# Sharing u and z between ScalarE and GpSimd at the two ends of a pipelined attention and mixture-of-experts kernel

### Which function is being tuned?

```python
x = x + conv_attention(layernorm_c(x))      # layernorm over the last axis, eps 1e-6
#   u = layernorm_c(x);  q,k,v = 1x1 convolutions of u;  softmax(q k^T) per head;  1x1 convolution;
#   layernorm over the last axis with gamma and beta
t = tokens(x)                               # 512 x 2048 tokens of 128
z = layernorm(t)                            # eps 1e-5
logits = z @ gate_w.T + gate_b              # 64 experts
probs = softmax(logits, axis=tokens); topv, topi = top_k(probs, 8)      # per image and expert
pooled[b,e] = sum_k topv * z[topi]
out = gelu([pooled, 1] @ w1[e]) ; out = [out, 1] @ w2[e]
t = t + scatter_add(topi, out * topv)
```

### Which lines change?

For the first 50 items (`SHARED`), ACT makes rows 0 and 1 of u and POOL rows 2 and 3, with a tensor_scalar of multiply and add for each row. A new semaphore `u_pool` counts POOL's halves, and all that wait for u wait for both. From z item 452 (`Z_ACT`, step 528) on, ACT makes z of three of every four items, one activation for each row, and POOL the fourth; `zn_act` counts ACT's items, and all that wait for z wait for both counts.

```diff
--- before.py
+++ after.py
@@ -49,6 +49,12 @@
 EQN = E // Q
 NG = E // 4
 SLOTS = NG + 7
+SHARED = NI + 18
+Z_ACT = 14 * NI + 4


 def program(nc, x, wq, bq, wk, bk, wv, wo, gamma, beta, gate_w, gate_b, w1, w2, out):
@@ -180,7 +186,7 @@
         s_setup_dve = sem("s_setup_dve")
         names = ("a_bn a_ln a_rstd a_nmu u_ready tru ut_ready gram g_copied a1 a1s att att_s "
                  "nmx pexp prs p_ready wp wps mt mt_ready my o_bn o_ln o_r scaled y gb "
-                 "z_bn z_ln z_r zn trz zt_ready lg lt_done seg_v seg_i seg_nm seg_exp "
+                 "z_bn z_ln z_r zn zn_act u_pool trz zt_ready lg lt_done seg_v seg_i seg_nm seg_exp "
                  "tick cand cross crossed xv t0 t1 t2 texp rsum tv").split()
         S = {n: sem("s_" + n) for n in names}
         s_tail = sem("s_tail"); s_prep = sem("s_prep"); s_bias = sem("s_bias")
@@ -226,6 +232,27 @@
             c, it = b
             base = 16 * (c // 2 + 1 + extra)
             return base if it is None else it * 16 + base
+        def shared(a, i):
+            return 2 if a[0] * NI + i < SHARED else 0
+        def wait_u(eng, a, i):
+            eng.wait_ge(S["u_ready"], cnt(a, NI, i + 1))
+            wait(eng, S["u_pool"], min(cnt(a, NI, i + 1), SHARED))
+        def on_act(a, i):
+            return a[0] * NI + i >= Z_ACT and i % 4 != 3
+        def wait_zn(eng, a, i):
+            n = cnt(a, NI, i + 1)
+            m = max(n - Z_ACT, 0)
+            m -= m // 4
+            wait(eng, S["zn"], n - m)
+            wait(eng, S["zn_act"], m)

         def bodies(eng, body):
             for c in range(LAST):
@@ -264,6 +291,7 @@
                         a, k = r

                         wait(sp, S["u_ready"], cnt(a, NI, IC * (k - XR + 1)))
+                        wait(sp, S["u_pool"], min(cnt(a, NI, IC * (k - XR + 1)), SHARED))
                         bv = val(a)
                         sp.dma_start(xa[:, k % XR:k % XR + 1, :],
                                      x_v[:, bass.ds(bv, 1), k * CW:(k + 1) * CW]).then_inc(s_x[k % XR], 16)
@@ -288,12 +316,12 @@
                              w2v[:, e:e + 1, :, :]).then_inc(s_w[slot // 4], 16)


-            sp.wait_ge(S["zn"], (NB - 1) * NI)
+            wait_zn(sp, (NB - 2, None), NI - 1)
             for k in range(NK):
                 sp.wait_ge(s_store[k], 16 * (NB // 2))
             for e in range(EQN):
                 weights(e)
-            sp.wait_ge(S["zn"], NB * NI)
+            wait_zn(sp, (NB - 1, None), NI - 1)
             for k in range(NK):
                 sp.wait_ge(s_store[NK + k], 16 * (NB // 2))
             sp.dma_start(b1s, w1[:, W, :]).then_inc(s_bias, 16)
@@ -352,9 +380,19 @@
                         pool.wait_ge(S["a_rstd"], cnt(a, NK, k + 1))

                         wait(pool, S["u_ready"], cnt(a, NI, IC * (k - 1)))
+                        wait(pool, S["u_pool"], min(cnt(a, NI, IC * (k - 1)), SHARED))
                         gp.tensor_tensor(nA[:, k % 2, :], stA[:, k % 2, :, 1], rA[:, k % 2, :], ALU.mult).then_inc(S["a_nmu"], 1)
                         pool.wait_ge(S["a_nmu"], cnt(a, 2 * NK, 2 * k + 1))
                         gp.tensor_scalar(nA[:, k % 2, :], nA[:, k % 2, :], -1.0, None, ALU.mult).then_inc(S["a_nmu"], 1)
+                    if (r := item(b, t, L_U)) and shared(*r):
+                        a, i = r
+                        k = i // IC
+                        pool.wait_ge(S["a_nmu"], cnt(a, 2 * NK, 2 * k + 2))
+                        for j in range(TI - shared(a, i), TI):
+                            h = i % IC * TI + j
+                            last = gp.tensor_scalar(utile(a, i, j), xa[:, k % XR, h * W:(h + 1) * W], rA[:, k % 2, h:h + 1],
+                                                    nA[:, k % 2, h:h + 1], ALU.mult, ALU.add)
+                        last.then_inc(S["u_pool"], 1)
                     if r := item(b, t, L_BETA):
                         a, i = r
                         pool.wait_ge(S["y"], cnt(a, NI, i + 1))
@@ -373,7 +411,7 @@
                         gp.dma_start(U[:, a[0] % 2, k:k + 1, :],
                                      x_v[:, bass.ds(bv, 1), k * CW:(k + 1) * CW],
                                      accum_op=ALU.add).then_inc(s_acc[a[0] % 2 * NK + k], 16)
-                    if r := item(b, t, L_ZN):
+                    if (r := item(b, t, L_ZN)) and not on_act(*r):
                         a, i = r
                         k = i // IC
                         pool.wait_ge(S["z_r"], cnt(a, NK, k + 1))
@@ -467,6 +505,7 @@
                         sc.activation(sA[:, :], stA[:, k % 2, :, 2], ACT.Ln, scale=1.0 / W, bias=eps[:, 0:1]).then_inc(S["a_ln"], 1)
                         act.wait_ge(S["a_ln"], cnt(a, NK, k + 1))
                         wait(act, S["a_nmu"], cnt(a, 2 * NK, 2 * (k - 1)))
+                        wait(act, S["u_pool"], min(cnt(a, NI, IC * (k - 1)), SHARED))
                         sc.activation(rA[:, k % 2, :], sA[:, :], ACT.Exp, scale=-0.5).then_inc(S["a_rstd"], 1)
                     if r := item(b, t, L_U):
                         a, i = r
@@ -475,7 +514,7 @@

                         wait(act, S["zn"], cnt(a, NI, i + 1 - 2 * NI))
                         wait(act, s_store[a[0] % 2 * NK + k], dma_uses(a, -1))
-                        for j in range(TI):
+                        for j in range(TI - shared(a, i)):
                             h = i % IC * TI + j
                             last = sc.activation(utile(a, i, j), xa[:, k % XR, h * W:(h + 1) * W], ACT.Identity,
                                                  scale=rA[:, k % 2, h:h + 1], bias=nA[:, k % 2, h:h + 1])
@@ -486,8 +525,21 @@
                         sc.activation(sZ[:, :], stZ[:, k % 2, :, 2], ACT.Ln, scale=1.0 / W, bias=eps[:, 2:3]).then_inc(S["z_ln"], 1)
                         act.wait_ge(S["z_ln"], cnt(a, NK, k + 1))

-                        wait(act, S["zn"], cnt(a, NI, IC * (k - 1)))
+                        if not (a[0] == 0 and k < 2):
+                            wait_zn(act, a if k else (a[0] - 1, None), IC * (k - 1) - 1 if k else NI - IC - 1)
                         sc.activation(rZ[:, k % 2, :], sZ[:, :], ACT.Exp, scale=-0.5).then_inc(S["z_r"], 1)
+                    if (r := item(b, t, L_ZN)) and on_act(*r):
+                        a, i = r
+                        k = i // IC
+                        act.wait_ge(S["z_r"], cnt(a, NK, k + 1))
+                        wait(act, S["trz"], cnt(a, NI, i - 1))
+                        o = i % IC * IW
+                        for j in range(TI):
+                            h = i % IC * TI + j
+                            last = sc.activation(zn[:, i % 2, j * W:(j + 1) * W], chunk(a, k)[:, o + j * W:o + (j + 1) * W],
+                                                 ACT.Identity, scale=rZ[:, k % 2, h:h + 1])
+                        last.then_inc(S["zn_act"], 1)
                     if r := item(b, t, L_EXP, SI):
                         a, s = r
                         act.wait_ge(S["seg_nm"], cnt(a, NS, s + 1))
@@ -635,14 +687,14 @@
                         last.then_inc(S["lg"], 1)
                     if r := item(b, t, L_TRU):
                         a, i = r
-                        pe.wait_ge(S["u_ready"], cnt(a, NI, i + 1))
+                        wait_u(pe, a, i)
                         wait(pe, S["ut_ready"], cnt(a, NI, i))
                         for j in range(TI):
                             last = te.transpose(T0[:, j * W:(j + 1) * W], utile(a, i, j), ident[:, :])
                         last.then_inc(S["tru"], 1)
                     if r := item(b, t, L_TRZ):
                         a, i = r
-                        pe.wait_ge(S["zn"], cnt(a, NI, i + 1))
+                        wait_zn(pe, a, i)
                         wait(pe, S["zt_ready"], cnt(a, NI, i))
                         for j in range(TI):
                             last = te.transpose(T1[:, j * W:(j + 1) * W], zn[:, i % 2, j * W:(j + 1) * W], ident[:, :])
```

### What does the profiler show before the change?

The page is one execution under the profiler, slowest core; times in us unless marked ns, Lnnn a source line. Parts: engine busy times, 40 slices in busy tenths (PEclk is TensorE's granted clock), DMA queues, the critical chain, the costliest instruction groups (busy, mean ns, idle before and its releaser), DMA issues.

```text
span 2258.4 us, 41478 instructions
## 1 busy us (share of the span) xinstructions
PE 1926.5 (85%) x11909; PEld 1286.4 (57%) x11909; DVE 1842.5 (82%) x4582; ACT 1853.2 (82%) x4711; POOL 1986.1 (88%) x2069
## 2 busy tenths in 40 slices
PE   4799999999999999999999999999999755455981
PEld 4666666666666666666666666666666422223551
DVE  4388899999999999999999999999999787622550
ACT  7999999999999999999999999999999544401220
POOL 1089999999999999999999999999999999672377
PEclk9999999999999999999999999999999999755795
DMA  4377888888888888888888888888886556813883
GB/s 157 123 220 221 223 216 226 212 233 209 225 215 226 218 225 222 224 224 222 223 221 221 223 221 222 224 222 222 223 220 175 150 147 152 233 48 94 233 184 32
DMA packets 111062, 447.86 MB, mean 198 GB/s; under 512 B 10576, under 2 KB 52405, under 8 KB 61685
## 3 DMA queue, kind: packets, MB, share of 16 engines
q1 hardware_dynamic: 81140, 302.61, 39.4%
q0 software_dynamic: 29696, 142.61, 35.4%
HBM read 306.78 MB, written 138.41 MB: 197 GB/s over the span
## 4 chain that ended last, share of the span: by engine, by line
POOL 48%; issue 17%; ACT 12%; PE 11%; DVE 7%; another core or an unknown queue 3%; DMA 1%; SPq 1%; POOLq 0%; ACTq 0%; DVEq 0%
POOL U L361 20%; POOL U L366 17%; ACT U L480 6%; POOL zn L382 5%; POOL U L373 3%; PE O L592 2%; PE G L659 2%; ACT UT L438 2%; POOL out_dram L416 1%; ACT zT L444 1%; PE T L648 1%; PE LT L634 1%; ACT LTS L453 1%; PE T L641 1%
## 5 line engine op out<-in xcount | busy, mean ns | idle before, releaser
L480 ACT ACTIVATE U<-xa,nA,rA 128x128 f32<-128x128 f32 x2048 | 837.2, 481 | 0.5 <-issue 0.5
L361 POOL TENSOR_TENSOR U<-U,bet 128x512 f32<-128x512 f32 x512 | 679.7, 1328 | 0.8
L659 PEld LDWEIGHTS G<-UT 128*128 128x128 f32 x4096 | 534.5, 192 | 230.4 <-issue 217.3
L382 POOL TENSOR_TENSOR zn<-U,rZ 128x512 f32<-128x512 f32 x512 | 586.2, 1145 | 17.6 <-PE T L648 13.9
L366 POOL TENSOR_TENSOR U<-U,rO 128x512 f32<-128x512 f32 x512 | 560.3, 1094 | 9.7 <-ACT rO L462 9.7
L659 PE MATMUL G<-UT 128*128 128x128 f32 x4096 | 541.7, 275 | 0.4 <-DVE Gs L865 0.4
L592 PE MATMUL O<-U,MT 128*128 128x512 f32 x1024 | 526.0, 595 | 0.0
L860 DVE BATCH_NORM_STATS2 stA<-xa 128x6 f32<-128x256 f32 x1024 | 384.8, 422 | 91.0 <-DMA xa<-in_x 48.3
L842 DVE BATCH_NORM_STATS2 stO<-O 128x6 f32<-128x256 f32 x1024 | 385.0, 419 | 56.7 <-PE O L592 55.0
L648 PE MATMUL T<-ident,zn 128*128 128x128 f32 x2048 | 326.6, 282 | 115.1 <-POOL zn L382 80.5
L641 PE MATMUL T<-ident,U 128*128 128x128 f32 x2048 | 324.5, 281 | 88.4 <-ACT UT L438 75.2
(11 more groups left out here) (146 smaller groups left out, 1575.5 us busy)
## 6 DMA issues: line engine op xcount, KB each, us to landing
xa<-in_x SPq DMA_DIRECT2D x128, 1024.0 KB, 5.9
U<-in_x POOLq DMA_DIRECT2D x128, 1024.0 KB, 8.3
out_dram<-U SPq DMA_DIRECT2D x128, 1024.0 KB, 7.3
U<-in_L_ffn_weight SPq DMA_DIRECT2D x128, 256.0 KB
xa<-out_dram,UT POOLq DMA_INDIRECT x64
out_dram<-U,UT POOLq DMA_INDIRECT x64
U<-in_L_ffn_weight SPq DMA_DIRECT2D x1, 128.0 KB
LTS<-in_L_conv_wq SPq DMA_DIRECT2D x1, 64.0 KB
```

Of the source, the lines that this page charges most:

```text
L361: gp.tensor_tensor(rows(a, i), rows(a, i), bet_b, ALU.add).then_inc(S["gb"], 1)
L382: gp.tensor_tensor(zn[:, i % 2, :].rearrange("p (h w) -> p h w", w=W), rows(a, i), rZ[:, k % 2, i % IC * TI:(i % IC + 1) * TI].unsqueeze(2 ...
L480: last = sc.activation(utile(a, i, j), xa[:, k % XR, h * W:(h + 1) * W], ACT.Identity, scale=rA[:, k % 2, h:h + 1], bias=nA[:, k % 2, h:h ...
L659: last = te.matmul(G[:, 0:P], v, v, start=(i == 0 and j == 0), stop=(i == NI - 1 and j == TI - 1))
```

### How long did it take before?

| | before |
|---|---|
| median of 3 runs | 2268.81 us (2262.73 to 2269.82) |
| the profiled execution | 2260.15 us, span 2258.4 us |
| PE / DVE / ACT / POOL busy | 85% / 82% / 82% / 88% |
| chain of waits, share by engine | POOL 48%, issue 17%, ACT 12%, PE 11%, DVE 7% |

### What was expected?

PE was to bound the fill at about 1.7 us per item and ACT's order the drain at 3.15; 16 + 14 - 5 = 25 us off 2268.8 gave 2244, stated as 2243 us, range 2223 to 2256.

### Did it help?

New time over old: 0.9722, so faster.

The changed kernel takes 2201.02 us (median of 9 runs, 2197.82 to 2212.55) against 2266.76 us (10 runs) of the kernel before beside it: ratio 0.9722, 95% interval 0.9702 to 0.9743, 65.7 us less. The forecast was 2243 us, in a range from 2223 to 2256: the right direction, with a gain of about 25 us where 65.7 were measured. The profiled execution took 2203.09 us.

A forecast was written before the change was run, and what follows sets the result against it.

The forecast's parts named there:

- ACT sets the pace of the fill, half of u takes 0.8 us from it, PE becomes the bound: Fill: ACT paces at 2.14 us per item; moving two of four rows takes 0.82, leaving PE the bound at about 1.7.
- the estimate of 0.3 to 0.5: Fill: one POOL row of u, 128 columns, should cost 0.3 to 0.5 us.
- PE needs 1.7 us per item, so the fill gives 16 us: Fill: PE shows 48.0 us for 28 items, 1.71 each; gain 0.43 us for about 38 items, 16 us.
- The last dozen shared items give nothing, and nothing behind takes the gain back: End of fill: output products also load PE, so no gain counted; POOL, full from there on, keeps the earlier gain.
- In the drain POOL would need 2.6 us per item, but ACT's order holds it at 3.15 us, so 14 us: Drain: POOL falls from 3.45 to 2.6 us per item, but ACT limits at 3.15; over 46 items, 14 us gained.
- the chain of copy, transposition and z: Drain, one item: ACT copies zT (0.58 us), PE transposes next z (0.69 us, two handovers), then ACT spends 1.64 on z.
- z on ACT costs 5 us in the last 13 items: Drain's end: POOL has no other work and z is slower on ACT than on POOL, so 5 us are lost.

### Why was the prediction wrong, and where it was right?

The main cause of the measured 65.7 us: at each end of the pipeline one engine set the pace while another had room, and moving a part of its work there let every item start sooner. In the fill, the first items, the time per item fell from 2.13 us (set by ACT) to 1.48 us (set by PE), and POOL's first beta came 25.8 us earlier; in the drain, the last items, POOL's time per item fell from 3.43 to 2.80 us, 30 us over 47 items, and a stall of DVE went with it, 5 us more. With the fill's change alone the kernel took 2241.5 us against 2264.8, with the drain's alone 2227.3.

- *ACT sets the pace of the fill, half of u takes 0.8 us from it, PE becomes the bound.* Right, and POOL's row of 0.45 us lay in the estimate of 0.3 to 0.5. ACT stays nearly as full as PE (47.80 and 48.34 us busy of 50).
- *PE needs 1.7 us per item, so the fill gives 16 us.* The first term that was mis-sized. It added the busy times of two groups, the transposes (18.0 us) and the Gram products (30.0 us), over 28 items. Matmuls of one group begin before the last of the other has ended, so the sum counts that overlap twice: in the changed kernel the two groups sum to 55.3 us in a window of 50. The true pace is 1.48 us from item 8 to item 32 (35.5 us for 24), and 0.65 us less over some 38 items is 25 us. The engine's own count shows less than the sum of groups: in the kernel before, over the 60 us that the prediction read, PE as a whole was busy for 43.57 us and not 48.0. That makes 1.56 us per item, and by the prediction's own sum (38 items from 2.14 us) an estimate of about 22 us for the fill.
- *The last dozen shared items give nothing, and nothing behind takes the gain back.* Right: at the copy of transposed u the lead is 21.8 us for item 32 and 25.9 for item 40, and at beta 25.8 for the first item and 25.7 for item 464.
- *In the drain POOL would need 2.6 us per item, but ACT's order holds it at 3.15 us, so 14 us.* This is the step that failed most: the chain of copy, transposition and z is not there, and it was given 14 us where the pace alone gave 30. The order of the stages was misread: the section on the kernel before says that ACT copies the transposed z at lag 79 and PE forms logits at lag 78; the constants in the kernel have it the other way, the copy at 78 and the logits at 79. When ACT begins z of item i, it needs the transposition of item i-2, and in the step it is in it has already copied that. No handover stands between copy and z, and the trace shows none: ACT's z has 0.0 us of idle time ahead of it. With ACT's z made to wait for one more transposition and nothing else changed, such a chain is there, the pace becomes 3.05 us, and the kernel takes 2234.4 us, 33 us slower. z on ACT also costs 1.26 us and not 1.64. The pace is then POOL's own, and that is 2.80 us and not 2.6: one z less frees 1.00 us on POOL, the distance from its start to the next, and not a third of an item (1.15 us), and where no z lies between them, beta starts 1.12 us after the multiplication instead of 1.00.
- *Not in the prediction: the stall.* In the profile before, DVE's cast of eight numbers lasted 10.0 and 11.0 us in the drain. With that cast moved to ACT and nothing else changed, the kernel before went from 2264.8 to 2256.3 us, of which 5 us show as an earlier POOL. With three quarters of the drain's z off POOL and all of u on ACT, the cast took 1.3 us at most. The trace of before has the cast among its rows with a mean of 9973 ns.
- *z on ACT costs 5 us in the last 13 items.* Wrong: from the last beta to the last copy of z the time went from 36.5 to 34.2 us. With the added wait it was 51.9, at a lower granted clock (0.61 instead of 0.81), so the absent chain is a likely reason and not a shown one.

The leads in the traces, 25.7 us up to the drain, 34.9 in it (30 of pace and 5 of stall) and 2.2 behind its last beta, make 62.8 us; the medians differ by 65.7 us. The ends of the two profiled executions lie only 57.1 us apart, since the expert part behind the pipeline ran 5.7 us longer in the changed one. Against the medians, the profiled execution of before was 6.6 us early and that of the changed kernel 2.1 us late. Over the six traces of this case the expert part takes 289.2 to 300.4 us, the shortest with a mean granted clock of TensorE of 0.69 and the longest with 0.64, which points to scatter with the clock. But all four kernels that share u or z took 297 us or more and the two that do not 292 or less, and with one trace of each it stays open whether some of the lead is given back there.

### What carries over to other kernels?

At the fill and the drain of a pipeline the limit is another than in steady state; write down for each end which engine is full and which is empty, and size the next bound by the engine's own busy time in that stretch, not by adding the busy times of its groups. Before pricing a chain over a double buffer, take the item numbers on both sides of the wait from the constants: one item more or less decided between no wait and a kernel 33 us slower. A tiny instruction with a mean of 10 us is a stall, and what lifts it may be less work on another engine.

### What did the runs show of the hardware?

- A DVE cast from one SBUF tile to another (128x8) stood for 10.0 us across eight tensor_tensor operations of POOL and one DMA issue that followed one another without a gap; statistics and tensor_tensor from PSUM beside the same POOL work took their usual 0.42 and 0.67 us, and on ACT the same cast took 0.21 us. The Trainium skill, "SBUF — State Buffer", the section on who interferes with whom, says that DVE and GpSimd share a pair of ports as an exclusive lock, held for a whole instruction, and that `cast` is among the operations that may want it. The trace agrees that the cast is held off while POOL works; that it stays out through eight POOL instructions, and not one, the Trainium skill's page does not say. That the ports are the cause was not isolated.
- In the kernel before, each of the last five casts beside POOL's pipeline work, short and long, ends 0.03 or 0.04 us after the recorded end of a POOL operation. In steady state (0.67 us, at 1690.00 us) the first such end is enough, with no idle time of POOL there, and POOL's records overlap by 0.03 us; around the long casts they overlap by about 0.9 us, and the cast ends only where one last operation is left. So a cast does not need an idle stretch of POOL. How closely POOL's next operations stand behind the running one may decide; no run changed that by itself.
- An activation of 128x128 with scale and bias by partition (u, from `xa`) starts 385 ns after the one before it, one with the scale alone (z, from `U`) 292 ns. Which of the differences does it was not isolated.
- POOL's tensor_scalar of 128x128 took 453 ns, ACT's activation of the same row 482. In a row of them, POOL's start 429 ns apart and ACT's 385.
